# A transformer layer on one core: the step laid out in four slots of one sequence instead of eight of half a sequence

## The diff under test

The two buffers of one bank for scores, and the two for turned scores, become one tensor of two banks each, which holds all eight heads of one sequence. A step has four slots instead of eight units. In each slot TensorE computes the scores of one sequence and the turned scores of another, eight matmuls each, ScalarE takes one exponential and VectorE one maximum of 1024 columns. The scores of a slot wait until the maximum of the slot before is taken, and the turned scores until the exponential is. The other work is laid out anew between them: the output projection and its sum with x come one step later, at the start of the step; the hidden layer's third and fourth part come in the step after the first two; both halves of the down projection follow each other; the scores' last sequence moves so that a step ends with the first sequence of the next group. The stacking DMAs of q start before those of k; the parts of the maxima are made in the same step as the last maximum of their group; the operations on VectorE, ScalarE and GpSimd follow the new order. The work on each element is the same. Waits that only repeat what is said here are left out of the diff.

```diff
-        s_ps = [ctx.enter_context(nc.psum_tensor(f"s_ps{b}", [P, T], F32)) for b in range(2)]
-        sT_ps = [ctx.enter_context(nc.psum_tensor(f"sT_ps{b}", [P, T], F32)) for b in range(2)]
+        s_ps, sT_ps = (ctx.enter_context(nc.psum_tensor(n, [P, H * P], F32)) for n in ("s_ps", "sT_ps"))
...
-        def sT_unit(u):
-            return (4, u + 4) if u < 4 else (3, u - 4)
+        def scored(w):
+            return (1, 0) if w == 3 else (2, w + 1)
+        def attended(w):
+            return (4, w + 2) if w < 2 else (3, w - 2)
...
+            def exponentials(t, r, w):
+                lag, s = attended(w)
+                if live(t, r, lag):
+                    act.wait_ge(sT_done, upto(t, r, lag, per=SEQS, plus=s + 1))
+                    if (v := upto(t, r, lag, per=2, plus=s // 2)) is not None:
+                        act.wait_ge(pv_done, v)
+                    act.activation(prob_sb[:, s % 2], sT_ps[:], ACT.Exp, scale=float(D) ** -0.5).then_inc(exp_done, 1)
...
+                exponentials(t, r, 0)
+                if live(t, r, 6):
+                    relu(t, r, 6, 2)
+                    relu(t, r, 6, 3)
+                exponentials(t, r, 1)
+                if live(t, r, 0):
...
+                    act.activation(xT_parts[:, HI], A[:], ACT.Copy).then_inc(xT_hi, 1)
+                if live(t, r, 7):
+                    apply2(t, r, 7, 1)
+                if live(t, r, 5):
...
+                    for s in range(SEQS):
+                        ins = act.activation(n_sb[:, s], z_sb[:, s], ACT.Identity, bias=shift1[:, s:s + 1],
+                                             scale=rs1[:, s:s + 1])
+                    ins.then_inc(n_done, 1)
+                exponentials(t, r, 2)
+                if live(t, r, 5):
...
+                    act.activation(nT_parts[:, HI], B[:], ACT.Copy).then_inc(nT_hi, 1)
+                if live(t, r, 0):
+                    hi_part(t, r, 0)
+                    hi_part(t, r, 1)
+                exponentials(t, r, 3)
+                if live(t, r, 5):
+                    relu(t, r, 5, 0)
+                    relu(t, r, 5, 1)
+                if live(t, r, 0):
...
+                    act.activation(v_ones[:, r % 4, :, :, 0:D], A[:].rearrange("p (s h d) -> p s h d", s=SEQS, h=H),
+                                   ACT.Copy).then_inc(v_copied, 1)
+                if live(t, r, 6):
+                    apply2(t, r, 6, 0)
...
+            def row_max(t, r, w):
+                lag, s = scored(w)
+                if live(t, r, lag):
+                    dve.wait_ge(s_done, upto(t, r, lag, per=SEQS, plus=s + 1))
+                    if (v := upto(t, r, lag, plus=-1)) is not None:
+                        dve.wait_ge(maxT_done, v)
+                    dve.reduce_max(max_sb[:, (r - lag) % 2, :, s], s_ps[:].rearrange("p (h k) -> p h k", h=H),
+                                   AX.X).then_inc(max_done, 1)
...
+                if live(t, r, 4):
+                    turn_out(t, r, 0)
+                row_max(t, r, 0)
+                if live(t, r, 5):
+                    dve.wait_ge(wo_done, upto(t, r, 5, plus=1))
+                    dve.wait_ge(xb_done, upto(t, r, 5, plus=1))
...
+                    dve.tensor_tensor(z_sb[:], A[:].rearrange("p (s m) -> p s m", s=SEQS), xb_sb[:, (r - 5) % 4],
+                                      ALU.add).then_inc(z_done, 1)
+                    dve.wait_ge(z_done, upto(t, r, 5, plus=1))
+                    statistics(t, r, 5, z_sb, st1, range(SEQS), st1_done)
...
+                    aggregate(t, r, 5, st1, mv1, st1_done, mv1_done)
+                if live(t, r, 4):
+                    invert(t, r, 0)
+                row_max(t, r, 1)
+                if live(t, r, 0):
+                    dve.wait_ge(xT_hi, upto(t, r, 0, plus=1))
...
+                    dve.tensor_tensor(xT_parts[:, REST], A[:], xT_parts[:, HI].bitcast(F32),
+                                      ALU.subtract).then_inc(xT_lo, 1)
+                if live(t, r, 6):
+                    add_y(t, r, 0)
+                    dve.wait_ge(y_done, upto(t, r, 6, per=2, plus=1))
+                    statistics(t, r, 6, y_sb, st2, (0, 1), st2_done)
+                    add_y(t, r, 1)
+                    dve.wait_ge(y_done, upto(t, r, 6, per=2, plus=2))
+                    statistics(t, r, 6, y_sb, st2, (2, 3), st2_done)
...
+                    aggregate(t, r, 6, st2, mv2, st2_done, mv2_done)
+                if live(t, r, 4):
+                    turn_out(t, r, 1)
+                row_max(t, r, 2)
+                if live(t, r, 4):
+                    invert(t, r, 1)
+                if live(t, r, 5):
+                    dve.wait_ge(nT_hi, upto(t, r, 5, plus=1))
...
+                    dve.tensor_tensor(nT_parts[:, REST], B[:], nT_parts[:, HI].bitcast(F32),
+                                      ALU.subtract).then_inc(nT_lo, 1)
+                if live(t, r, 0):
+                    rest(t, r, 0)
+                    rest(t, r, 1)
+                    mid(t, r, 0)
+                if live(t, r, 2):
+                    mT, max_rest = oT_ps[0:H * SEQS, 0:P], oT_ps[0:H * SEQS, P:2 * P]
+                    dve.wait_ge(maxT_done, upto(t, r, 2, plus=1))
...
+                    dve.tensor_scalar(max_parts[:, HI], mT, -1.0, None, ALU.mult).then_inc(max_hi, 1)
+                    dve.wait_ge(max_hi, upto(t, r, 2, plus=1))
+                    dve.scalar_tensor_tensor(max_rest, mT, -1.0, max_parts[:, HI],
+                                             ALU.mult, ALU.subtract).then_inc(max_rest_made, 1)
+                    dve.wait_ge(max_rest_made, upto(t, r, 2, plus=1))
+                    dve.tensor_copy(max_parts[:, MID], max_rest).then_inc(max_mid, 1)
+                    dve.wait_ge(max_mid, upto(t, r, 2, plus=1))
+                    dve.tensor_tensor(max_parts[:, LO], max_rest, max_parts[:, MID],
+                                      ALU.subtract).then_inc(max_parts_made, 1)
+                if live(t, r, 0):
+                    mid(t, r, 1)
+                row_max(t, r, 3)
+                if live(t, r, 4):
+                    turn_back(t, r)
...
+            def scores(t, r, w):
+                lag, s = scored(w)
+                if live(t, r, lag):
+                    tok = slice(s * P, (s + 1) * P)
+                    if s == 0:
+                        pe.wait_ge(stack_loaded[(r - lag) % 2], upto_dma(t, r, lag, per=STACK_DMAS * DMA))
+                    if (v := upto(t, r, lag, per=SEQS, plus=s)) is not None:
+                        pe.wait_ge(max_done, v)
+                    for h in range(H):
+                        ins = pe.matmul(s_ps[:, h * P:(h + 1) * P], stack[0:PROD, (r - lag) % 4, 0, h, tok],
+                                        stack[0:PROD, (r - lag) % 4, 1, h, tok], start=True, stop=True)
+                    ins.then_inc(s_done, 1)
+            def scores_turned(t, r, w):
+                lag, s = attended(w)
+                if live(t, r, lag):
+                    tok = slice(s * P, (s + 1) * P)
+                    if s == 0:
+                        pe.wait_ge(max_rows_loaded, upto(t, r, lag, per=MAXROWS * DMA, plus=MAXROWS * DMA))
+                    if (v := upto(t, r, lag, per=SEQS, plus=s)) is not None:
+                        pe.wait_ge(exp_done, v)
+                    for h in range(H):
+                        ins = pe.matmul(sT_ps[:, h * P:(h + 1) * P], stack[:, (r - lag) % 4, 1, h, tok],
+                                        stack[:, (r - lag) % 4, 0, h, tok], start=True, stop=True)
+                    ins.then_inc(sT_done, 1)
...
+                scores(t, r, 0)
+                scores_turned(t, r, 0)
+                if live(t, r, 5):
+                    pe.wait_ge(onT_made, upto(t, r, 5, plus=1))
+                    pe.wait_ge(v_copied, upto(t, r, 0))
+                    for s in range(SEQS):
+                        ins = pe.matmul(A[:, s * P:(s + 1) * P], onT_sb[:, s * P:(s + 1) * P], wo_sb[:],
+                                        start=True, stop=True)
+                    ins.then_inc(wo_done, 1)
+                if live(t, r, 6):
+                    hidden(t, r, 6, 2)
+                    hidden(t, r, 6, 3)
+                if live(t, r, 0):
+                    pe.wait_ge(x_loaded[r % 2], upto_dma(t, r, 0))
+                    if (v := upto(t, r, 5, plus=1)) is not None:
+                        pe.wait_ge(z_done, v)
+                    elif (v := upto(t, r, 0)) is not None:
+                        pe.wait_ge(v_copied, v)
+                    transposes(A, [x_sb[:, r % 2, s] for s in range(SEQS)]).then_inc(xT_done, 1)
+                scores(t, r, 1)
+                scores_turned(t, r, 1)
+                if live(t, r, 6):
+                    down(t, r, 0)
+                    down(t, r, 1)
+                if live(t, r, 4):
+                    attend(t, r, 4, 1)
+                scores(t, r, 2)
+                scores_turned(t, r, 2)
+                if live(t, r, 5):
```

(115 more changed lines are left out.)

357 lines of the change are left out of this document (81 added, 276 removed).

## The computation

```python
# H = 8 heads, D = 16, FF = 512
q = (route @ wq + bq).reshape(b_, r_, k_, H, D)      # k and v alike
scores = jnp.einsum('brkhd,brnhd->brknh', q, k) / D ** 0.5
attn = jax.nn.softmax(scores, axis=3)
out = jnp.einsum('brknh,brnhd->brkhd', attn, v).reshape(b_, r_, k_, m_)
out = out @ wo + bo
x = _layernorm(route + out, ln1_g, ln1_b)
ff = jax.nn.relu(x @ w1 + b1) @ w2 + b2
return _layernorm(x + ff, ln2_g, ln2_b)
```

## The kernel as it stood

| | |
|---|---|
| median of three executions | 4756.37 us |
| the profiled execution: its own time, its span | 4760.15 us, 4758.1 us |
| steps | 256 |
| TensorE busy (PE) | 4435.0 us, 93% |
| VectorE busy (DVE) | 3915.0 us, 82% |
| ScalarE busy (ACT) | 3391.7 us, 71% |
| GpSimd busy (POOL) | 3623.5 us, 76% |
| granted TensorE clock | 0.994 |
| mean duration, ScalarE: exponential of 512 columns; nT's first part; q's or k's first part | 597; 600; 689 ns |
| mean duration, VectorE: y (half); aggregate (one of eight a step); inverting; nT's second part; one of the four operations on the maxima's parts | 353 and 385; 156; 237; 692; 261 to 286 ns |
| issue of the four matmuls of one unit of scores, start to start | 0.23 us |

### Its profile

How to read it: one execution, slowest core, us unless ns; L and a number is a source line. 1 busy time by engine, 2 the same in 40 slices (tenths; PEclk the granted TensorE clock), 3 DMA queues, 4 the chain that set the end, 5 groups by cost and what they waited for, 6 DMA issues and landing times.

```text
span 4758.1 us, 159188 instructions
## 1 busy us (share of the span) xinstructions
PE 4435.0 (93%) x51984; PEld 3739.4 (79%) x51984; DVE 3915.0 (82%) x11275; ACT 3391.7 (71%) x6401; POOL 3623.5 (76%) x4620
## 2 busy tenths in 40 slices
PE   5999999999999999999999999999999999999998
PEld 4787878877878877878878778878787878787886
DVE  5888888878888888888888878888888888888886
ACT  2777777767777776777777767777776777777776
POOL 4777777777777777777777777777777777777776
PEclk9999999999999999999999999999999999999999
DMA  4444444444444444444444444444444444444441
GB/s 116 115 121 119 120 120 117 122 113 119 119 120 116 122 115 122 114 121 116 123 116 121 119 116 116 123 116 121 119 121 110 123 116 121 119 121 116 120 121 53
DMA packets 756319, 556.46 MB, mean 117 GB/s; under 512 B 95872, under 2 KB 755328, under 8 KB 755456
## 3 DMA queue, kind: packets, MB, share of 16 engines
q1 hardware_dynamic: 755456, 545.81, 42.4%
HBM read 69.47 MB, written 67.11 MB: 29 GB/s over the span
## 4 chain that ended last, share of the span: by engine, by line
PE 51%; DVE 27%; issue 11%; ACT 7%; SPq 1%; DVEq 1%; ACTq 0%; POOL 0%; DMA 0%; POOLq 0%
PE bankC L629 10%; PE bankB L629 9%; DVE max_sb L535 7%; PE bankA L745 6%; PE oT_ps L645 6%; PE s_ps L662 5%; PE sT_ps L676 4%; DVE st L494 4%; PE bankB L607 4%; DVE xT_parts L559 4%; DVE ob_sb L466 4%; ACT parts L362 4%; PE bankC L601 3%; DVE onT_sb L479 3%; ACT xT_parts L407 3%
## 5 line engine op out<-in xcount | busy, mean ns | idle before, releaser
L379 ACT ACTIVATE prob_sb<-sT_ps 128x512 f32<-128x512 f32 x2048 | 1222.7, 597 | 1067.5 <-PE sT_ps L676 1067.3
L535 DVE TENSOR_REDUCE max_sb<-s_ps 128x4 f32<-128x512 f32 x2048 | 1367.6, 668 | 7.3 <-PE s_ps L662 6.1
L266 POOL TENSOR_TENSOR parts<-rest_sb,parts 128x512 bf16<-128x512 f32 x512 | 595.8, 1164 | 503.7 <-DVE parts L459 503.7
L662 PE MATMUL s_ps<-stack 96*128 96x128 bf16 x8192 | 811.7, 222 | 20.5 <-issue 14.2
L676 PE MATMUL sT_ps<-stack 99*128 99x128 bf16 x8192 | 796.9, 219 | 3.7 <-DMA stack<-max_parts 3.6
L662 PEld LDWEIGHTS s_ps<-stack 96*128 96x128 bf16 x8192 | 531.8, 98 | 339.2 <-issue 317.6
L645 PE MATMUL oT_ps<-prob_sb,v_ones 128*32 128x128 f32 x16384 | 555.1, 276 | 0.0
L676 PEld LDWEIGHTS sT_ps<-stack 99*128 99x128 bf16 x8192 | 547.8, 97 | 5.6 <-DMA stack<-max_parts 4.0
L466 DVE STREAM_TRANSPOSE ob_sb<-oT_ps 128x512 f32<-128x512 f32 x512 | 364.5, 712 | 203.5 <-PE oT_ps L645 192.7
L645 PEld LDWEIGHTS oT_ps<-prob_sb,v_ones 128*32 128x32 f32 x16384 | 417.2, 110 | 123.3 <-issue 90.6
L629 PE MATMUL bankC<-w_sb,h_sb 128*128 128x128 f32 x4096 | 513.0, 278 | 0.0
(11 more groups left out here) (80 smaller groups left out, 9256.1 us busy)
## 6 DMA issues: line engine op xcount, KB each, us to landing
stack<-parts SPq DMA_DIRECT2D x3072, 128.0 KB, 2.5
x_sb<-in_x SPq DMA_DIRECT2D x256, 256.0 KB, 3.1
out<-out_sb SPq DMA_DIRECT2D x256, 256.0 KB, 3.3
stack<-max_parts SPq DMA_DIRECT2D x768, 8.0 KB, 1.9
w_sb<-in_L_conv_w SPq DMA_DIRECT2D x2, 256.0 KB, 3.1
be_row<-in_L_conv_ln_b SPq DMA_DIRECT2D x2, 256.0 KB, 20.4
g_row<-in_L_conv_ln_g SPq DMA_DIRECT2D x2, 256.0 KB, 23.7
bo_row<-in_L_conv_bo SPq DMA_DIRECT2D x1, 256.0 KB, 8.9
```

Source lines behind the costliest of these rows:

```text
L266: pool.tensor_tensor(parts[:, r % 2, 3 * c + LO], rest_sb[:, c], parts[:, r % 2, 3 * c + MID], ALU.subtract).then_inc(lo_split, 1)
L379: act.activation(prob_sb[:, n % 4], sT_ps[n % 2][:], ACT.Exp, scale=float(D) ** -0.5).then_inc(exp_done, 1)
L535: dve.reduce_max(max_sb[:, (r - 2) % 2, half * HU:(half + 1) * HU, s], s_ps[n % 2][:].rearrange("p (h k) -> p h k", h=HU), AX.X).then_inc( ...
L662: ins = pe.matmul(s_ps[n % 2][:, j * P:(j + 1) * P], stack[0:PROD, (r - 2) % 4, 0, h, tok], stack[0:PROD, (r - 2) % 4, 1, h, tok], start=T ...
```

## A guess before measuring

The prediction took a loop through TensorE and VectorE as the bound: 17.7 us plus 0.1 for hand-overs, 17.8 us a step. 256 x 17.8 + 127 gave about 4684 us; it predicted 4680 us, range 4570 to 4790 us.

## Measured

Faster: a run takes 4.9% less time than it did.

The changed kernel takes 4525.68 us (median of four runs, 4524.12 to 4527.8), against 4757.39 us for the kernel before on the same chip. The ratio is 0.9513, with a 95% interval from 0.9497 to 0.9530: 232 us less, outside the range of the forecast, on its fast side. The mean granted clock of TensorE is 0.990, against 0.994 before, so the clock explains none of the gain.

A forecast was written before the change was run, and what follows sets the result against it.

The forecast's parts named there:

- The direction and the mechanism: Output projection on TensorE: moved a step later behind the next first scores, its wait of 220.9 us should go; faster 0.72.
- The size of that wait: TensorE before the output projection: waiting for the turned-back attention output costs 0.87 us a step; without it about 17.2 us.
- A wait that was not seen: TensorE's waits in the kernel before: the projection's, 220.9 us over 255 times, was called the only one that recurs.
- The loop through the single score banks: Last maximum through TensorE's second down projection, about 8.8 us, then VectorE to the last maximum, about 8.9: 17.8 with hand-overs.
- all hand-overs: Inside that loop, from ScalarE to VectorE: first parts of nT, q and k arrive just in time, 0.1 us.
- The wider operations: Maxima and exponentials over eight heads instead of four: VectorE saves 0.5 us a step, ScalarE about 0.9 us.
- Steps and ends: Whole run before: 256 steps of 18.09 us are 4631 us, the two ends about 127 us, kept for the forecast.
- The case named as faster than said: The step after the change: if VectorE keeps pace, 17.3 us a step, about 4555 us; no separate chance given.

## Looking back

### Why the prediction was wrong

The main cause of the measured gain is that TensorE no longer waits for the turned-back attention output before the output projection. In the kernel before, with that wait alone removed by reading another group's output, the time fell from 4757 to 4470.06 us, 287 us. In the changed kernel, with the projection alone put back ahead of the step's first scores, the time rose from 4525.68 to 4803.51 us, 278 us. That is 46 us more than the kernel before, so the rest of the change, without the new place of the projection, brings no gain. The forecast failed because its sum went by a loop of 17.8 us a step, where the step came to 17.25 us.

- **The direction and the mechanism.** The prediction said that the projection, issued a step later and behind the next first scores, would lose its wait. It did: 220.9 us of wait over 255 times before, none after. This was right.
- **The size of that wait.** The prediction took the listed idle time, 0.87 us a step, as its whole price, and put TensorE's own need at 17.2 us. The wait costs 1.12 us a step. The matmuls ahead of it are drawn as busy for 0.94 us, where 0.78 us pass without a wait, and those of the projection pass in 0.99 us instead of 0.89. This term was mis-sized, but the sum did not go by it, since the prediction put the loop at more. With the wait alone removed a step took 17.08 us. The wait also explains most of a number that looked like less work: TensorE's busy time fell 100.1 us after the change, and 70.5 us with the wait alone removed and no matmul moved.
- **A wait that was not seen.** The prediction called the projection's wait the only one that recurs. The transposes of n waited for xT's second part too, in a bank that both used. This stood in the rows of weight loads (60.9 us over 240 times, against 2.7 us in the matmul rows), about 0.19 us a step from start to start, and went with the change of banks; its price was not isolated.
- **The loop through the single score banks.** The prediction laid out a loop from the last maximum over TensorE's down projection and through VectorE to the next last maximum, and gave it 8.8 + 8.9 + 0.1 = 17.8 us. The loop is real: with 0.35 us of a cast taken out of it the changed kernel took 4468.91 us, 57 us less. Its size was wrong, and this is the step that failed: a step takes 17.25 us. Over 256 steps that is 141 us of the forecast's error. Both parts of the loop were too long. In one mid-kernel step 8.47 us pass from the end of the last maximum (2415.22) to the second half of y (2406.50 and a step of 17.19 us) and 8.72 us from there to the end of the last maximum; the means over 203 steps are 8.48 and 8.71 us. In the first part TensorE's groups take 8.36 us from start to start, not 8.8; the prediction does not list the groups of its 8.8 us, so what made it too long stays open. For VectorE's part I had added the durations of its instructions. VectorE also waits 0.31 us for nT's first part alone, where the prediction put all hand-overs at 0.1 us, so a part of the error cancelled by luck. The instructions overlap: the timeline below shows rests of 0.74 us that follow each other after 0.66 us, and a transpose of 0.69 us after which the maximum starts at 0.61.

```profile
2407.88 0.69 DVE L475 STREAM_TRANSPOSE ob_sb<-oT_ps 128x512 f32<-128x512 f32 x1
2408.49 1.19 DVE L497 TENSOR_REDUCE max_sb<-s_ps 128x8 f32<-128x1024 f32 x1
2409.60 0.23 DVE L481 RECIPROCAL recip<-ob_sb 128x16 f32<-128x16 f32 x1
2410.14 0.69 DVE L577 TENSOR_TENSOR nT_parts<-bankB,nT_parts 128x512 fp32r<-128x512 f32 x1 [0.31 <-ACT nT_parts L420]
2410.75 0.74 DVE L460 SCALAR_TENSOR_TENSOR rest_sb<-bankA,bq_col,parts 128x512 f32<-128x512 f32 x1
2411.41 0.74 DVE L460 SCALAR_TENSOR_TENSOR rest_sb<-bankC,bk_col,parts 128x512 f32<-128x512 f32 x1
2412.07 0.42 DVE L468 CAST parts<-rest_sb 128x512 bf16<-128x512 f32 x1
```

- **The wider operations.** The prediction gave VectorE 0.5 us a step for maxima of 1024 instead of 512 columns, and ScalarE 0.9 us. Split again into halves, the maxima cost 7 us in all and the exponentials 13 us. VectorE was busy 46.7 us more with the split, 0.18 us a step: 0.05 us a maximum and not 0.13. For ScalarE the busy time fell by 0.72 us a step in all, and the split gave back 0.19 of it. The forecast did not rest on these savings, since its sum went by the loop. By the Trainium skill, page "VectorE: DVE Perf Modes", section "The TRN2 errata — SBUF-src ops pay a fixed extra latency per instruction", an operation that reads PSUM has 120 fixed cycles on top of one for each element at 0.96 GHz, which I estimate as 0.66 and 1.19 us for 512 and 1024 columns. The durations agree (668 and 1200 ns). If a second instruction cost that fixed part in full, it would be 0.125 us; with the split a maximum cost 0.05 us more.
- **Steps and ends.** The prediction took one step of 18.09 us for the mean and the remainder, 127 us, for the ends. The mean over 255 steps is 18.20 us, so the ends and the stray waits were mixed. After the change 256 steps of 17.25 us leave 107 us for the ends: 20 us of the forecast's error.
- **The case named as faster than said,** VectorE keeping pace at 17.3 us and 4555 us, is nearly what came, and the measured time is faster still. It already lay outside the range, which began at 4570 us.

The account of the 0.95 us a step, from the start times of TensorE's groups (means over 400 to 4000 us of both traces): the projection's wait gives 1.12 and the transposes' wait 0.19. Back come 0.34 us of the hidden product's wait for the rests (1.12 us from start to start against 0.78) and 0.27 us before the scores (both products with v and the start of scores behind them, 2.37 us a step against 2.10). That leaves 0.70. The last 0.25 us is a sum of small differences: shorter are one hidden product (0.70 us instead of 0.78), the maxima's transpose (0.03 instead of 0.11), the projections of q and k (1.49 instead of 1.56 for both), the transposes of x and n (0.80 instead of 0.86) and the down projection (3.72 instead of 3.75); the scores and turned scores together take 0.08 us longer. These differences are measured, and their causes were not isolated.

### What to carry to other kernels

Price a recurring wait of TensorE from the start of the group before it to the start of the group behind it, and subtract what the same groups take where nothing is waited for; the listed idle time gave 0.87 us of 1.12 here. Add up a chain on VectorE by starts, not by durations, and read the waits of the weight loads beside those of the matmuls. When a result of VectorE's last operation feeds TensorE, put independent matmuls between: four matmuls moved behind 16 others were worth more than all the widening, 278 us against about 20. Single buffers cost little here: the loop through them held the changed kernel up by about 0.2 us a step.

### What was not expected of the hardware

TensorE's busy time is no measure of its work: it fell from 4435.0 to 4364.5 us with the same matmuls in the same places, when a wait was taken away. Nor is 17.3 us, its busy time over 256 steps, what it needs in one: the kernel before without that wait takes 17.08 us a step. Two maxima of 512 columns (665 ns each) cost only 0.05 us more busy time than one of 1024 (1200 ns), since instructions of VectorE overlap by 0.08 us. The kernel before, with the one wait gone, is faster (4470 us) than the changed kernel (4526 us), although its maxima and exponentials are half as wide and TensorE switches between scores and other work twice as often.
